# Product-key experts: the sums of first and second key scores made by GpSimd instead of VectorE

## The chip, the cores and the metric

The kernel runs on one core of one Trainium2 chip. A core has five engines that run side by side and meet only at semaphores: TensorE (PE in the profile, with its weight loads as PEld), VectorE (DVE), ScalarE (ACT), GpSimd (POOL) and SyncE (SP). The metric is the device time of one execution in microseconds (us), lower is better.

## The reference

The program is a stack of four layers of cross attention and feed-forward networks on a stream x of 2 x 1024 tokens of width 256. The change touches only the feed-forward part of layer 2, a layer of experts that are looked up by product keys (HEADS = 8, NUM_KEYS = 64, K = 16):

```python
q = (x_norm @ wq).reshape(B, T, HEADS, 2, DIM_KEY)
sim = jnp.einsum('bthpd,hkpd->pbthk', q, keys)
s1, i1 = jax.lax.top_k(sim[0], K)
s2, i2 = jax.lax.top_k(sim[1], K)
all_scores = (s1[..., :, None] + s2[..., None, :]).reshape(B, T, HEADS, K * K)
final_scores, pk = jax.lax.top_k(all_scores, K)
final_idx = jnp.take_along_axis(all_idx, pk, axis=-1)
hidden = jnp.einsum('btd,bthkd->bthk', x_norm, expert_down[final_idx])
hidden = jax.nn.gelu(hidden, approximate=False) * jax.nn.relu(final_scores)
out = jnp.einsum('bthk,bthkd->btd', hidden, expert_up[final_idx])
```

## The kernel before

`product_key_experts` works on 16 tiles of 128 tokens (TILES), a token to a partition. It gathers nothing. For each tile it computes all 4096 hidden units densely and multiplies them by a dense matrix of weights, which is zero where an expert isn't among the best 16 of a head.

The weights of a tile are made so. `ranks` (VectorE) takes the best 16 of 64 scores on both sides of each head into `best`, by max, match_replace, max, and then the indices of the first side by max_index. `bounds` (VectorE) adds the few pairs of ranked scores that can be among the best 16 of a head (seven small sums into `pairs`), ranks them, and leaves the 16th score, slightly lowered, in `least`. `values(t, half)` (VectorE) then makes, for each head, the table `value[:, half, h]` of 16 x 32 numbers: a best first score plus each of 32 second scores. It is written by a sum (tensor_tensor, L1683) and gated in place by a scalar_tensor_tensor (L1688), which keeps it where it is at least `least` and sets it to zero elsewhere. These two are called "add" and "gate" below. There are 8 heads and 2 halves of the second keys, so 16 adds and 16 gates a tile, in batches of four adds and four gates.

TensorE turns each half of `value` once all its eight gates are done (`turn_values`, L1509), four transposes to a PSUM bank, and ScalarE copies them to `valueT` (L1605). `hot_rows` (VectorE) makes one-hot rows of the first keys (L1698), TensorE multiplies them with `valueT` to weights (`weights`, L1522), VectorE multiplies the hidden units by these (`weigh`, L1705), and TensorE projects the result (`project`, L1532).

Each engine runs a list in fixed order. TensorE's for a tile is: first half of the hidden units (L1495), scores of the next tile (L1474, L1487), the transpose of the key numbers (L1501), then the 16 fills of transposed values with the other hidden units between them, the weights, the projection. VectorE's is: ranks, bounds, `leave` of the tile before (L1711), values of half 0, values of half 1, three `hot_rows`, and then `weigh` and `hot_rows` in turns. Two PSUM banks serve all fills. GpSimd does two powers on a 128x16 tile at the start of this stage (L1565, L1567) and nothing after them.

`s.link(ins)` makes VectorE wait until `ins` is complete; with a second argument it raises that semaphore after the wait.

Of the kernel before, what the change touches and what calls it, by code (L numbers as in the profile page):

```python
# [21 lines left out]
ALU = mybir.AluOpType  # L22
# [3 lines left out]
P = 128  # L26
B, S, D = 2, 1024, 256
TILES = B * S // P
# [1366 lines left out]
def product_key_experts(nc, g, dram):  # L1395

    HEADS, KEYS, TOP = 8, 64, 16
    SIDES = 2 * HEADS
    ROWS = HEADS * TOP
    HALF = KEYS // 2  # L1400
    PAIRS = ((0, 1, 16), (1, 1, 8), (2, 1, 5), (3, 1, 4), (4, 1, 3), (5, 3, 2), (8, 8, 1))
    NPAIRS = sum(n * width for _, n, width in PAIRS)
    CHUNK = 16
    CHUNKS = P // CHUNK
    RING = 3
    VT_FILLS, HID_FILLS, SIM_FILLS = KEYS // 4, HALF // 4, 2
    FILLS = HID_FILLS + SIM_FILLS + VT_FILLS
    ps = g.ps
    with ExitStack() as ctx:
        st = Stage(nc, ctx, "pk")  # L1410
# [7 lines left out]
        sims, rest = st.sb("sims", [P, 2, SIDES, KEYS]), st.sb("rest", [P, SIDES, KEYS])  # L1418
        best = st.sb("best", [P, SIDES, TOP])
        index = st.sb("index", [P, HEADS, TOP], U32)  # L1420
        number, numberT = st.sb("number", [P, ROWS]), st.sb("numberT", [P, P])
        pairs, top, least = st.sb("pairs", [P, HEADS, NPAIRS]), st.sb("top", [P, HEADS, TOP]), st.sb("least", [P, HEADS])
        value = st.sb("value", [P, 2, HEADS, TOP, HALF])
# [11 lines left out]
            hot_ready, weight_ready, weighted, y_ready, tile_done = (st.sem(n) for n in (  # L1435
                "row_ready", "xT_psum_ready", "xT_ready", "filled", "emptied", "number_ready", "numberT_psum_ready",
                "numberT_ready", "value_ready", "hot_ready", "weight_ready", "weighted", "y_ready", "tile_done"))
        W, WORK, XT, Y = 0, 4, 6, 7
        WBUF = 4
        NUMBER = D  # L1440
# [2 lines left out]
        @block.sync  # L1443
        def _(sp):
            sp.dma_start(wqT, dram["L2_ffn_wqT"]).then_inc(keys_loaded, 16)
            sp.dma_start(keysT, dram["L2_ffn_keysT"]).then_inc(keys_loaded, 16)
            sp.dma_start(gain[:], dram["L2_ffn_norm"]).then_inc(gain_loaded, 16)
            sp.dma_start(iota[:], dram["iota64"].partition_broadcast(P)).then_inc(iota_loaded, 16)
            sp.dma_start(down[:].rearrange("p c j e -> p c (j e)"), dram["L2_ffn_down"].rearrange("(c p) e -> p c e", p=P))\
                .then_inc(down_loaded, 16)  # L1450
            sp.dma_start(up[:].rearrange("p j d -> p (j d)"), dram["L2_ffn_up"]).then_inc(up_loaded, 16)
# [15 lines left out]
        number_of = {what: n for n, what in enumerate(order)}  # L1467

        @block.tensor
        def _(pe):  # L1470
# [74 lines left out]
            for t in range(TILES):  # L1545
                for kind, _, k in tile_fills(t):
                    if kind == "hidden":
                        hidden_units(t, k)
                    elif kind == "value":
                        if k == 0:  # L1550
                            turn_number(t)
                        turn_values(t, k)
                    elif k == 0:
                        turn_x(t + 1)
                        similarities(t + 1)
                weights(t)
                if t == 0:
                    pe.wait_ge(up_loaded, 16)
                project(t)

        @block.gpsimd
        def _(pool):
            half_power = g.minus_half[:, 0:1].broadcast_to([P, TILES])
            pool.wait_ge(var_ready, 1)
            nc.gpsimd.tensor_tensor(rstd[:], power[:], half_power, ALU.pow).then_inc(rstd_ready, 1)  # L1565
            pool.wait_ge(second_ready, 1)
            nc.gpsimd.tensor_tensor(scale[:], power[:], half_power, ALU.pow).then_inc(second_rstd_ready, 1)  # L1567

        @block.scalar
        def _(act):  # L1570
# [40 lines left out]
            for t in range(TILES):  # L1611
                for kind, _, k in tile_fills(t):
                    if kind == "hidden":
                        hidden_units(t, k)
                    elif kind == "value":
                        if k == 0:
                            turned_number(t)
                        turned_values(t, k)
                    elif k == 0:
                        turned_x(t + 1)  # L1620
                        similarities(t + 1)

        @block.vector
        def _(dve):
            s = Steps(dve, steps_done)
            ranked = best[:].rearrange("p (h s) k -> p h s k", s=2)
# [7 lines left out]
            def ranks(t):  # L1634

                dve.wait_ge(emptied, number_of["sims", t, SIM_FILLS - 1] + 1)
                for k in range(SIDES):
                    last = nc.vector.max(best[:, k, 0:8], sims[:, t % 2, k, :])
                s.link(last)
                for k in range(SIDES):  # L1640
                    last = nc.vector.match_replace(rest[:, k, :], best[:, k, 0:8], sims[:, t % 2, k, :], MASKED)
                s.link(last)
                for k in range(SIDES):
                    last = nc.vector.max(best[:, k, 8:16], rest[:, k, :])
                for h in range(HEADS):
                    nc.vector.max_index(index[:, h, 0:8], best[:, 2 * h, 0:8], sims[:, t % 2, 2 * h, :])
                s.link(last)
                for h in range(HEADS):
                    last = nc.vector.max_index(index[:, h, 8:16], best[:, 2 * h, 8:16], rest[:, 2 * h, :])
                s.link(last)  # L1650
                if t:
                    dve.wait_ge(numberT_psum_ready, t)
                nc.vector.tensor_copy(number[:], index[:].rearrange("p h a -> p (h a)")).then_inc(number_ready, 1)
# [20 lines left out]

            def values(t, half):

                if t:
                    dve.wait_ge(filled, number_of["value", t - 1, (half + 1) * (VT_FILLS // 2) - 1] + 1)
                keys = sims[:, t % 2].rearrange("p (h s) k -> p h s k", s=2)[:, :, 1, half * HALF:(half + 1) * HALF]
                for h0 in range(0, HEADS, 4):  # L1680
                    heads = slice(h0, h0 + 4)
                    for h in range(h0, h0 + 4):
                        last = nc.vector.tensor_tensor(value[:, half, h], ranked[:, h, 0, :].unsqueeze(2).broadcast_to([P, TOP, HALF]),  # L1683
                                                       keys[:, h].unsqueeze(1).broadcast_to([P, TOP, HALF]), ALU.add)
                    s.link(last)
                    for h in range(h0, h0 + 4):
                        part = value[:, half, h].rearrange("p a k -> p (a k)")
                        nc.vector.scalar_tensor_tensor(out=part, in0=part, scalar=least[:, h:h + 1], in1=part,  # L1688
                                                       op0=ALU.is_ge, op1=ALU.mult).then_inc(value_ready, 1)

            def hot_rows(n):
                k = n % CHUNKS
# [21 lines left out]
            for t in range(TILES):  # L1714
                last = nc.vector.bn_stats(stats[:, t, :], g.x[:, t, :])
            s.link(last)
            for t in range(TILES):
                last = nc.vector.bn_aggr(agg[:, t, :], stats[:, t, :])
# [14 lines left out]
            for t in range(TILES):  # L1733
                if t < TILES - 1:
                    take_row(t + 1)
                ranks(t)
                bounds(t)
                if t:
                    leave(t - 1)
                for half in range(2):  # L1740
                    values(t, half)
                for k in range(RING):
                    hot_rows(CHUNKS * t + k)
                for k in range(CHUNKS):
                    weigh(CHUNKS * t + k)
                    if k + RING < CHUNKS:
                        hot_rows(CHUNKS * t + k + RING)
# [584 lines left out]
def attention_layer(layer):  # L2332
    def stage(nc, g, dram):
        cross_attention(nc, g, dram, layer)
    return stage


STAGES = [(1, linear_attention), (2, sign_network), (3, attention_layer(1)), (4, expert_layer_1), (5, attention_layer(2)), (6, product_key_experts), (7, attention_layer(3)),
          (8, transformer_layer_3)]

# [104 lines left out]
```

## Time and profile before

| | |
|---|---|
| median of 3 runs | 3370.19 us (3363.88 to 3384.74) |
| profiled execution | 3390.26 us, span 3388.4 us |
| TensorE busy / VectorE busy / GpSimd busy | 2803.0 / 2131.7 / 305.7 us |
| mean granted TensorE clock | 0.908 of full speed |
| stage of product-key experts, first to last tile | about 1222 to 2305 us of the span |
| one middle tile of it | 67.5 us |

The span is the time from the first to the last instruction of the profiled execution; the profiled execution's own time is 1.9 us above its span and 20.1 us above the median. Busy times are sums of instructions; a wait is charged to the instruction of another engine that ended it.

### The profile page before, as it was taken

The numbers are of one execution on the slowest core, as the hardware profiler recorded it, in microseconds if no ns is written. First come the engines' busy times: TensorE is split into PE (matmuls) and PEld (weight loads), VectorE is DVE, ScalarE is ACT, GpSimd is POOL, SyncE is SP. The second block draws the span as 40 slices with busy tenths as digits, with TensorE's granted clock in tenths as the row PEclk, the third lists the DMA queues.
The fourth block names the chain that finished last, engine by engine and source line by source line (L and its number), as shares of the span: only waits on it lengthen the run. The fifth ranks groups of instructions, "written<-read, shape, count | busy, mean of one in ns | idle before, by whom it ended". The sixth has DMA issues, their size and how long they took to land. (4 is left out here: it accounts for less than half of the span.)

```text
span 3388.4 us, 57762 instructions
## 1 busy us (share of the span) xinstructions
PE 2803.0 (83%) x23906; PEld 2353.9 (69%) x23906; DVE 2131.7 (63%) x5564; ACT 1090.7 (32%) x2036; POOL 305.7 (9%) x276
## 2 busy tenths in 40 slices
PE   5997985999679869999999999886785488885995
PEld 3885774999647658878887888786673244445995
DVE  4335565777555557787788678865575556626774
ACT  3222221666322221122112212221231145542663
POOL 0000001344100000000000000001000000001552
PEclk8997996999869979999999999998897679976998
DMA  2000002556300030000000000001000300002664
GB/s 61 1 1 16 1 1 84 196 207 214 123 13 1 1 131 2 2 2 2 2 2 1 2 2 1 2 2 52 1 1 13 115 28 30 30 4 96 211 211 156
DMA packets 59107, 171.10 MB, mean 50 GB/s; under 512 B 14171, under 2 KB 39774, under 8 KB 52446
## 3 DMA queue, kind: packets, MB, share of 16 engines
q0 software_dynamic: 15456, 110.90, 9.4%
q1 hardware_dynamic: 43390, 56.51, 5.0%
q8 instruction: 189, 3.10, 0.4%
q14 instruction: 72, 0.59, 0.1%
HBM read 140.91 MB, written 26.21 MB: 49 GB/s over the span
## 5 line engine op out<-in xcount | busy, mean ns | idle before, releaser
L1264 PE MATMUL ps<-ex_xT,ex_parts 128*115 128x256 f32 (+1 forms) x2760 | 356.4, 286 | 19.1 <-DVE ex_parts L1352 15.8
L1264 PEld LDWEIGHTS ps<-ex_xT,ex_parts 128*115 128x115 f32 (+1 forms) x2760 | 338.9, 185 | 23.8 <-issue 19.6
L1522 PE MATMUL ps<-pk_valueT,pk_hot 128*64 128x32 f32 x8192 | 307.4, 263 | 11.0 <-ACT pk_valueT L1605 11.0
L1522 PEld LDWEIGHTS ps<-pk_valueT,pk_hot 128*64 128x64 f32 x8192 | 305.0, 154 | 14.0 <-ACT pk_valueT L1605 14.0
L1591 ACT ACTIVATE pk_hidden<-ps 128x512 f32<-128x512 f32 x128 | 76.4, 597 | 689.9 <-PE ps L1495 689.9
L1495 PE MATMUL ps<-pk_xT,pk_down 128*128 128x128 f32 x2048 | 248.7, 279 | 6.6 <-ACT pk_valueT L1605 6.6
L2195 DVE TENSOR_REDUCE ah_partial<-ps 128x8 f32<-128x1024 f32 (+2 forms) x192 | 178.4, 955 | 115.6 <-PE ps L2069 113.5
L1495 PEld LDWEIGHTS ps<-pk_xT,pk_down 128*128 128x128 f32 x2048 | 238.2, 193 | 14.0 <-ACT pk_valueT L1605 12.6
L1705 DVE TENSOR_TENSOR pk_hidden<-pk_hidden,ps 128x512 f32<-128x512 f32 x128 | 88.1, 688 | 250.4 <-PE ps L1522 250.4
L1532 PE MATMUL ps<-pk_up,pk_hidden 128*128 128x256 f32 x1024 | 225.3, 381 | 12.7 <-DVE pk_hidden L1705 12.7
L392 PE MATMUL ps<-xa_values_w,xa_probsT 128*128 128x256 f32 x960 | 226.1, 392 | 3.2 <-ACT xa_probsT L441 3.2
L367 PE MATMUL ps<-xa_scores_w,xa_xT 128*128 128x462 f32 (+1 forms) x864 | 215.4, 390 | 11.2 <-DVE xa_xT L472 11.2
L1532 PEld LDWEIGHTS ps<-pk_up,pk_hidden 128*128 128x128 f32 x1024 | 193.3, 190 | 40.7 <-DVE pk_hidden L1705 14.1
L1509 PE MATMUL ps<-g_ident,pk_value 128*128 128x128 f32 x1024 | 162.3, 292 | 60.9 <-DVE pk_value L1688 38.9
L392 PEld LDWEIGHTS ps<-xa_values_w,xa_probsT 128*128 128x128 f32 x960 | 184.2, 196 | 33.9 <-ACT xa_probsT L441 5.2
L1352 DVE TENSOR_TENSOR ex_parts<-mx_raw,ex_parts 128x690 fp32r<-128x690 f32 (+4 forms) x253 | 203.7, 852 | 5.2 <-ACT ex_parts L1307 4.2
L1509 PEld LDWEIGHTS ps<-g_ident,pk_value 128*128 128x128 f32 x1024 | 132.0, 194 | 90.9 <-DVE pk_value L1688 50.0
L2155 ACT ACTIVATE ah_probs<-ps 128x1024 f32<-128x1024 f32 (+1 forms) x160 | 145.6, 938 | 153.8 <-PE ps L2088 153.4
L1307 ACT ACTIVATE ex_parts<-mx_raw 128x690 fp32r<-128x690 f32 (+4 forms) x253 | 177.1, 761 | 54.9 <-PEq L137 54.9
L1280 PE MATMUL ps<-ex_parts,ex_h_parts 115*128 115x256 f32 (+1 forms) x1380 | 183.2, 282 | 2.7 <-DVE ex_h_parts L1375 2.7
L1688 DVE SCALAR_TENSOR_TENSOR pk_value<-pk_value,pk_least 128x512 f32<-128x512 f32 x256 | 175.4, 748 | 2.3
L367 PEld LDWEIGHTS ps<-xa_scores_w,xa_xT 128*128 128x128 f32 x864 | 157.9, 208 | 26.5 <-issue 10.8
(337 smaller groups left out, 4569.5 us busy)
## 6 DMA issues: line engine op xcount, KB each, us to landing
ex_results<-result SPq DMA_DIRECT2D x32, 256.0 KB, 2.9
q_parts<-ph_qkT SPq DMA_DIRECT2D x12, 512.0 KB, 4.1
ah_q<-q_parts SPq DMA_DIRECT2D x32, 192.0 KB
normal<-rt_rows SPq DMA_DIRECT2D x2, 2048.0 KB, 7.6
pk_down<-in_L_ffn_down SPq DMA_DIRECT2D x1, 4096.0 KB, 18.4
pk_up<-in_L_ffn_up SPq DMA_DIRECT2D x1, 4096.0 KB
ah_k<-k_parts SPq DMA_DIRECT2D x16, 192.0 KB
g_x<-in_x SPq DMA_DIRECT2D x1, 2048.0 KB
```

Source lines behind the costliest of these rows:

```text
L367: last = nc.tensor.matmul(out, xT[:, n % 2, left, c, :], scores_w[:, right, b, c, cols], start=(c + left + right == 0), stop=(full and (c, ...
L392: last = nc.tensor.matmul(ps[:, OUT, 0:D], probsT[0:w, n % 2, c, :], values_w[0:w, n // TB, c, :], start=(c == 0), stop=(c == HKC - 1))
L1264: last = nc.tensor.matmul(ps[0:R, bank, j * SLOTS:(j + 1) * SLOTS], parts[:, b % 2, left, w:w + R], xT[:, b % 2, right, k, :], start=(k + ...
L1280: last = nc.tensor.matmul(ps[:, Y + n, 0:D], h_parts[0:R, u % 2, left, j * SLOTS + n * P:j * SLOTS + (n + 1) * P], parts[0:R, b % 2, right ...
L1307: nc.scalar.activation(parts[:, b % 2, 0, start:start + size], raw[:, b % 2, start:start + size], ACT.Copy)\
L1352: nc.vector.tensor_tensor(parts[:, b % 2, 1, start:start + size], raw[:, b % 2, start:start + size], parts[:, b % 2, 0, start:start + size ...
L1495: last = nc.tensor.matmul(ps[:, bank, n * P:(n + 1) * P], down[:, c, 4 * k + n, :], xT[:, t % 2, c, :], start=(c == 0), stop=(c == DC - 1))
L1509: last = nc.tensor.transpose(ps[:, bank, n * P:(n + 1) * P], value[:, half, :, :, 4 * own + n].rearrange("p h a -> p (h a)"), g.ident[:])
L1522: last = nc.tensor.matmul(ps[half * KEYS:(half + 1) * KEYS, W + n % WBUF, i * HALF:(i + 1) * HALF], hot[:, n % RING, i, :], valueT[:, half ...
L1532: last = nc.tensor.matmul(ps[:, Y, 0:D], hidden[:, j, :], up[:, j, :], start=(j == 0), stop=(j == HALF - 1))
L1688: nc.vector.scalar_tensor_tensor(out=part, in0=part, scalar=least[:, h:h + 1], in1=part, op0=ALU.is_ge, op1=ALU.mult).then_inc(value_ready, 1)
L2195: return nc.vector.tensor_reduce(partial[:, n % 2, sort, :, p, t], src, AX_X, ALU.max)
```

## The change

The 256 adds leave VectorE and are issued by GpSimd, as the same tensor_tensor on the same data. GpSimd waits for `best_ready`, which VectorE raises when the second max of `ranks` is complete, so ahead of the max_index operations and of `bounds`, and then makes all 16 adds of the tile one after another, with `value_added` raised by each. VectorE's gates each wait for their own add. The link that stood behind the first eight max_index operations stands ahead of them now.

```diff
+        best_ready, value_added = st.sem("best_ready"), st.sem("value_added")
...
             nc.gpsimd.tensor_tensor(scale[:], power[:], half_power, ALU.pow).then_inc(second_rstd_ready, 1)
+            first_best = best[:].rearrange("p (h s) k -> p h s k", s=2)[:, :, 0, :]
+            for t in range(TILES):
+                pool.wait_ge(best_ready, t + 1)
+                for half in range(2):
+                    if t:
+                        pool.wait_ge(filled, number_of["value", t - 1, (half + 1) * (VT_FILLS // 2) - 1] + 1)
+                    keys = sims[:, t % 2].rearrange("p (h s) k -> p h s k", s=2)[:, :, 1, half * HALF:(half + 1) * HALF]
+                    for h in range(HEADS):
+                        nc.gpsimd.tensor_tensor(value[:, half, h], first_best[:, h].unsqueeze(2).broadcast_to([P, TOP, HALF]),
+                                                keys[:, h].unsqueeze(1).broadcast_to([P, TOP, HALF]), ALU.add).then_inc(value_added, 1)
...
                 for k in range(SIDES):
                     last = nc.vector.max(best[:, k, 8:16], rest[:, k, :])
+                s.link(last, best_ready)
                 for h in range(HEADS):
                     nc.vector.max_index(index[:, h, 0:8], best[:, 2 * h, 0:8], sims[:, t % 2, 2 * h, :])
-                s.link(last)
                 for h in range(HEADS):
                     last = nc.vector.max_index(index[:, h, 8:16], best[:, 2 * h, 8:16], rest[:, 2 * h, :])
...
             def values(t, half):
-                if t:
-                    dve.wait_ge(filled, number_of["value", t - 1, (half + 1) * (VT_FILLS // 2) - 1] + 1)
-                keys = sims[:, t % 2].rearrange("p (h s) k -> p h s k", s=2)[:, :, 1, half * HALF:(half + 1) * HALF]
-                for h0 in range(0, HEADS, 4):
-                    heads = slice(h0, h0 + 4)
-                    for h in range(h0, h0 + 4):
-                        last = nc.vector.tensor_tensor(value[:, half, h], ranked[:, h, 0, :].unsqueeze(2).broadcast_to([P, TOP, HALF]),
-                                                       keys[:, h].unsqueeze(1).broadcast_to([P, TOP, HALF]), ALU.add)
-                    s.link(last)
-                    for h in range(h0, h0 + 4):
-                        part = value[:, half, h].rearrange("p a k -> p (a k)")
-                        nc.vector.scalar_tensor_tensor(out=part, in0=part, scalar=least[:, h:h + 1], in1=part,
-                                                       op0=ALU.is_ge, op1=ALU.mult).then_inc(value_ready, 1)
+                for h in range(HEADS):
+                    part = value[:, half, h].rearrange("p a k -> p (a k)")
+                    dve.wait_ge(value_added, HEADS * (2 * t + half) + h + 1)
+                    nc.vector.scalar_tensor_tensor(out=part, in0=part, scalar=least[:, h:h + 1], in1=part,
+                                                   op0=ALU.is_ge, op1=ALU.mult).then_inc(value_ready, 1)
```

VectorE, behind the bound of a tile, before:

```order
L1671 MAX pk_top<-pk_pairs 128x8 x8
L1673 TENSOR_SCALAR pk_least<-pk_top 128x8
L1683 TENSOR_TENSOR pk_value<-pk_best,pk_sims 128x512 x4
L1688 SCALAR_TENSOR_TENSOR pk_value<-pk_value,pk_least 128x512 x4
L1683 TENSOR_TENSOR pk_value<-pk_best,pk_sims 128x512 x4
L1688 SCALAR_TENSOR_TENSOR pk_value<-pk_value,pk_least 128x512 x4
L1683 TENSOR_TENSOR pk_value<-pk_best,pk_sims 128x512 x4
L1688 SCALAR_TENSOR_TENSOR pk_value<-pk_value,pk_least 128x512 x4
L1683 TENSOR_TENSOR pk_value<-pk_best,pk_sims 128x512 x4
L1688 SCALAR_TENSOR_TENSOR pk_value<-pk_value,pk_least 128x512 x4
L1698 TENSOR_TENSOR pk_hot<-pk_numberT,pk_iota 128x1024 x3
```

and now, the same place from the seven small sums of `bounds` (here L1671) on:

```order
L1671 TENSOR_TENSOR pk_pairs<-pk_best 128x8x6
L1671 TENSOR_TENSOR pk_pairs<-pk_best 128x8x8
L1676 MAX pk_top<-pk_pairs 128x8 x8
L1679 MATCH_REPLACE pk_pairs<-pk_top,pk_pairs 128x50 x8
L1682 MAX pk_top<-pk_pairs 128x8 x8
L1684 TENSOR_SCALAR pk_least<-pk_top 128x8
L1691 SCALAR_TENSOR_TENSOR pk_value<-pk_value,pk_least 128x512 x16
L1701 TENSOR_TENSOR pk_hot<-pk_numberT,pk_iota 128x1024 x3
```

The 16 gates now stand in one row on VectorE with no add between them. GpSimd, the whole stage, before and now (two fences):

```order
L1561 UNCONDITIONAL_BRANCH
L1565 TENSOR_TENSOR pk_rstd<-pk_power,g_minus_half 128x16
L1567 TENSOR_TENSOR pk_scale<-pk_power,g_minus_half 128x16
L1409 UNCONDITIONAL_BRANCH
L136 ISA
```

```order
L1562 UNCONDITIONAL_BRANCH
L1566 TENSOR_TENSOR pk_rstd<-pk_power,g_minus_half 128x16
L1568 TENSOR_TENSOR pk_scale<-pk_power,g_minus_half 128x16
L1577 TENSOR_TENSOR pk_value<-pk_best,pk_sims 128x512 x256
L1409 UNCONDITIONAL_BRANCH
```

The 256 adds of the 16 tiles stand on GpSimd, which had nothing there.

## Rows read from the trace of the kernel before

**Rows 1.** The page's first part: busy time and share of each engine.

```profile
PE 2803.0 (83%) x23906; PEld 2353.9 (69%) x23906; DVE 2131.7 (63%) x5564; ACT 1090.7 (32%) x2036; POOL 305.7 (9%) x276
```

**Rows 2.** Windows: stretch, length, busy PE, PEld, DVE, ACT, POOL; granted clock, DMA.

```profile
1495.00:1560.00 65.00, 59.30 (x770) 53.41 (x768) 48.81 (x170) 15.35 (x29) 0.00 (x0) 1.00 0.01 2
...
2210.00:2275.00 65.00, 57.23 (x754) 53.47 (x755) 50.95 (x186) 12.92 (x24) 0.00 (x0) 0.97 0.01 2
```

**Rows 3.** Waits of the stage, 1235 to 2290: total, times, longest.

```profile
PE ps L1509 <- DVE pk_value L1688: 38.9, 30, 14.7
```

**Rows 4.** Timeline of TensorE: start, length, instruction, idle before it and its releaser.

```profile
1248.06 1.97 PE L1509 MATMUL ps<-g_ident,pk_value 128*128 128x128 f32 x8 [14.67 <-DVE pk_value L1688]
...
1518.38 0.27 PE L1501 MATMUL ps<-g_ident,pk_number 128*128 128x128 f32 x1
1519.14 1.16 PE L1509 MATMUL ps<-g_ident,pk_value 128*128 128x128 f32 x8 [0.48 <-DVE pk_value L1688]
...
1522.42 0.60 PE L1509 MATMUL ps<-g_ident,pk_value 128*128 128x128 f32 x4
...
1527.90 0.71 PE L1509 MATMUL ps<-g_ident,pk_value 128*128 128x128 f32 x4 [0.25 <-ACT pk_hidden L1591]
1529.50 1.17 PE L1509 MATMUL ps<-g_ident,pk_value 128*128 128x128 f32 x8 [0.89 <-DVE pk_value L1688]
...
1539.67 19.44 PE L1522 MATMUL ps<-pk_valueT,pk_hot 128*64 128x32 f32 x512 [0.69 <-ACT pk_valueT L1605]
...
2258.04 1.97 PE L1509 MATMUL ps<-g_ident,pk_value 128*128 128x128 f32 x8 [5.07 <-DVE pk_value L1688]
...
2262.33 0.60 PE L1509 MATMUL ps<-g_ident,pk_value 128*128 128x128 f32 x4
```

**Rows 5.** Timeline of VectorE in the same middle tile.

```profile
1497.98 2.13 DVE L1644 MAX8 pk_best<-pk_rest 128x8 f32<-128x64 f32 x16
...
1503.39 0.98 DVE L1660 TENSOR_TENSOR pk_pairs<-pk_best 128x128 f32<-128x128 f32 x7
...
1508.03 0.17 DVE L1673 TENSOR_SCALAR pk_least<-pk_top 128x8 f32<-128x8 f32 x1
...
1508.64 2.49 DVE L1683 TENSOR_TENSOR pk_value<-pk_best,pk_sims 128x512 f32<-128x512 f32 x4
...
1526.71 2.74 DVE L1688 SCALAR_TENSOR_TENSOR pk_value<-pk_value,pk_least 128x512 f32<-128x512 f32 x4
```

**Rows 6.** Groups by line and shape: count, busy us, mean ns, idle before.

```profile
L1683 DVE TENSOR_TENSOR pk_value<-pk_best,pk_sims 128x512 f32<-128x512 f32 x208 | 129.5, 686 | 0.0
L1688 DVE SCALAR_TENSOR_TENSOR pk_value<-pk_value,pk_least 128x512 f32<-128x512 f32 x208 | 142.5, 748 | 1.9
...
L1567 POOL TENSOR_TENSOR pk_scale<-pk_power,g_minus_half 128x16 f32<-128x16 f32 x1 | 2.9, 2894 | 0.7 <-DVE pk_power L1725 0.7
...
L651 POOL MEMSET fc_values<- 128x2048 f32 x1 | 1.8, 1807 | 0.0
L652 POOL MEMSET xa_values_w<- 128x512 f32 x3 | 1.6, 526 | 0.0
...
L122 POOL TENSOR_TENSOR sn_rstd_head<-sn_power_head,g_minus_half 128x4 f32<-128x4 f32 x1 | 1.0, 1006 | 40.9 <-DVE sn_power_head L110 40.9
```

**Rows 7.** Timelines of GpSimd and VectorE in the expert stage, 640 to 646.

```profile
640.39 1.00 POOL L1235 DMA_INDIRECT result<-ex_y,mx_slots  x1 [0.96 <-ACT ex_y L1323]
641.69 1.41 POOL L1235 DMA_INDIRECT result<-ex_y,mx_slots  x1 [0.30 <-issue]
...
644.70 1.15 POOL L1223 DMA_INDIRECT ex_xblk<-normal,mx_slots  x1 [0.30 <-issue]
```

```profile
641.37 1.67 DVE L1352 TENSOR_TENSOR ex_parts<-mx_raw,ex_parts 128x690 fp32r<-128x690 f32 x2
...
644.33 0.69 DVE L1375 TENSOR_TENSOR ex_h_parts<-ex_h,ex_h_parts 115x512 fp32r<-115x512 f32 x1 [0.70 <-ACT ex_h_parts L1336]
645.00 1.67 DVE L1352 TENSOR_TENSOR ex_parts<-mx_raw,ex_parts 128x690 fp32r<-128x690 f32 x2
```

## The prediction

> **What bounds the kernel now.** I read the busy shares first: TensorE is busy for 83% of the span, VectorE for 63%, GpSimd for 9% [rows 1]. That is an average over eight stages, so the next view is the window of one middle tile of the stage that the change touches: 59.3 of 65 us on TensorE, 48.8 on VectorE, nothing on GpSimd, at the full granted clock of 1.00 [rows 2]. TensorE bounds the tile, and VectorE can only matter where TensorE waits for it. The waits of the stage say where and how much: TensorE sat idle 38.9 us in 30 waits before L1509, the transposes of the values, until the last gate of VectorE was done, and the longest was 14.7 us [rows 3]. The timeline splits this sum [rows 4]. In the first tile TensorE has nothing else to do and waits 14.67 us; in the last tile 5.07 us; in each of the 14 tiles between it waits 0.48 us for half 0 (1519.14) and 0.89 us for half 1 (1529.50), 1.37 in all, and 14 x 1.37 + 14.67 + 5.07 = 38.9. So in a middle tile TensorE and VectorE reach the values almost together. A change that makes VectorE earlier can win at most these 1.37 us a tile; one that makes the values later is paid nearly in full, since behind the last transposes the weights start as soon as ScalarE has copied (1539.67). This is a lopsided bet: little to gain, and no slack on the other side.
>
> **What is removed.** VectorE loses 16 adds a tile of 686 ns each [rows 6]; four of them take 2.49 us [rows 5], so one is issued every (2.49 - 0.686) / 3 = 0.60 us, and a tile is relieved of some 9.9 us with the links between the batches. The gates stay: (2.74 - 0.748) / 3 = 0.664 us each [rows 5, 6], 10.6 us for sixteen. The moved link costs nothing: one wait of VectorE is taken away and one put in. All other instructions of all engines keep their places.
>
> **What is added.** GpSimd starts when the second max of the ranks is complete, at 1500.1 in the tile shown (1497.98 + 2.13), some 8.5 us before VectorE makes its first add today (1508.64) [rows 5]. It has 16 adds to make. What one takes there no row shows. The nearest are GpSimd's fills: 128x512 in 526 ns and 128x2048 in 1807 ns, so 0.834 ns an element and 0.10 us fixed, for one stream written and none read; and its powers, 1006 ns for 4 elements and 2894 for 16, so 0.38 us fixed for a tensor_tensor [rows 6] (the rest of a power is its arithmetic and says nothing of an add). An add reads two streams and writes one. If the two reads follow each other and the write is hidden, it takes 2 x 427 + 100 = 0.95 us; if all three streams follow each other and the larger fixed cost counts, 3 x 427 + 375 = 1.66 us. I take the middle, 1.30 us, and keep both ends. It cannot be below VectorE's 0.60 by these rows.
>
> Taken by itself that rate would do. Half 0 would be added at 1500.2 + 8 x 1.30 = 1510.6, half 1 at 1521.0; the gates would run from 1508.7 without adds between them and be done with half 0 at 1514.0 and with half 1 at about 1521.7, while TensorE comes for half 0 at 1518.65 (1518.38 + 0.27) and, that having been in time, for half 1 at 1528.1 (1527.90 + 0.71 less today's first wait of 0.48) [rows 4].
>
> **The shared way to the data.** The question is whether GpSimd's adds and VectorE's operations with two inputs in SBUF can run at the same time. The trace has one place that speaks of it [rows 7]. GpSimd's indirect DMA takes 1.00 us when it starts at 640.39. The same operation started at 641.69, 0.3 us behind the start of two VectorE additions with two SBUF inputs (641.37, two in 1.67 us, so until 643.04), takes 1.41 us and ends at 643.10, just behind them. The one at 644.70 takes 1.15 us and ends at 645.85, where the first of the two additions from 645.00 ends. The VectorE additions keep their length. So GpSimd is held up by VectorE's two-input operations, even for work that moves little data; the price for an add, and whether VectorE is held up in its turn by an add that came first, the trace does not show. The gate has `value` as both of its tensor inputs, and the seven small sums of `bounds` read `best` twice, so both are of the kind that held GpSimd up.
>
> The Trainium skill, in "SBUF — State Buffer", section "Who interferes with whom", states this as a rule: a VectorE instruction with two SBUF inputs contends with a GpSimd instruction that reads SBUF, and whichever starts first keeps the shared interface for its whole length while the other is blocked. The rows above agree as far as they go. By this rule the adds and the gates of a tile are laid end to end; by the view that the engines are independent they overlap fully, and the sum would be a gain of some 30 us instead of a loss.
>
> I take it that they exclude each other, in either direction. Then one tile's work on the shared way is 16 adds x 1.30 = 20.8 us, the seven small sums 0.98 us, and 16 gates x 0.664 = 10.6 us, together 32.4 us. It starts at 1500.2 with the first add and has no gap (GpSimd always has an add ready, and near the end each gate waits for its add), so the last gate is done at 1532.6. Today it is done at 1526.71 + 2.74 = 1529.45. If VectorE, whose instructions stand closer together, keeps the way once it has it, half 0 comes first: its gates start at about 1509 and need 5.3 us and one or two adds in between, so half 0 is ready near 1517, ahead of TensorE's 1518.65. TensorE then arrives for half 1 at 1528.1 and waits until 1532.65. **That is 4.5 us of waiting a tile instead of 1.37, or +3.15 us a tile.** What cover is gone: nothing else of VectorE is near the path; its three `hot_rows` follow at 1532.6 and take 3.5 us, and the weights start only 10.2 us behind the transposes of half 1.
>
> There is a second term. In the last tile TensorE waited 5.07 us, and its first transposes then took 1.97 us instead of 1.16; from there to the next group it needed 4.29 us (2258.04 to 2262.33) instead of 3.28 (1519.14 to 1522.42) [rows 4], and the window's granted clock is 0.97 instead of 1.00 [rows 2]. A wait of 4.5 us a tile is nearly as long, so I charge 1.0 us a tile for the clock.
>
> **The sum.** Middle tiles: 14 x (3.15 + 1.0) = 58 us. First tile, which lies 271.1 us ahead of the one shown (1248.06 against 1519.14): the last gate would be ready at 1532.6 - 271.1 = 1261.5, and TensorE, which comes to half 1 9.5 us behind half 0 at the full clock and some 11 us behind it at the lower one, wants it near 1259.5, so +2. Last tile, 738.9 us behind: 1532.6 + 738.9 = 2271.5 against 2258.04 + 9.5 + 1.0 = 2268.5, +3. Together +63 us, against the profiled execution's 3390.3: 3453 us. That execution lies 20 us above the median of the runs, so the median of the changed kernel is forecast at 3370 + 63 = **3433 us**. The bounds of the add's price move it like this: at 0.95 us the tile's shared work is 26.8 us, the last gate is done at 1527.0, and the change wins what an independent GpSimd would win; at 1.66 us it is 38.2 us, and a tile loses 8.9 us, the kernel some 150.
>
> The Trainium skill gives a price for such an add, in "GPSIMD Engine Reference", section "Performance versus the Vector engine": 4497 ns for 2048 fp32 elements at some 2.6 cycles an element, which gives an estimate of 1.1 to 1.2 us for 512. With 1.2 the sum would be 30.8 us of shared work and +1.6 us a tile, some +40 us in all. No run here shows it yet.
>
> **The rivals.**
>
> First, **no exclusion between the engines** (or an add of 1.0 us or less): the values are always in time. Each middle tile wins 1.37 us, the first and last some 5 us each, since half 0 is ready 5.1 us earlier: 19 + 10 + 1 for the last tile's clock = 30 us. 3340 us. For it: no VectorE row of [rows 7] is longer for a GpSimd operation beside it. Against it: GpSimd's rows are. This is the side of "not slower", and it decides where the shared work falls below 1528.1 - 1500.2 = 27.9 us, which is an add of 1.02 us.
>
> Second, **the engines take strict turns.** Each of the seven small sums of `bounds` waits for an add. The first waits for the third add, until 1504.1, and six more cost 1.44 us each, so the sums end near 1512.9 instead of 1504.4, `least` comes at 1516.7, and the first gate must wait for the thirteenth add, until 1518.1. The gates of half 0 and the last three adds take 9.2 us: half 0 is ready at 1527.3 instead of 1519.1, +8.2, less the wait at half 1 that is gone, +7.3 a tile, with the clock 8.3. 14 x 8.3 + 16 for the ends = +132: 3502 us. For it: VectorE links between its steps and gives the way up there. Against it: the seven sums stand 0.14 us apart and need no link.
>
> Third, **GpSimd is too slow by itself.** With c the price of an add and nothing excluded, half 1 is late from 1500.2 + 16 c + 0.75 > 1528.1, so c > 1.70. At 2.0 a tile would lose 3.5 us and 1 for the clock: 3370 + 70 = 3440 us. This is above my upper bound, so it is unlikely.
>
> That the change does not do what it says can be left out: the adds stand on GpSimd's list and none on VectorE's.
>
> **How the numbers follow.** The forecast's case (exclusion, VectorE first) 0.42; strict turns 0.15; too slow by itself 0.06; no exclusion or a cheap add 0.27; exclusion with an add near 1.05 to 1.15, which ends between 3350 and 3404 us, 0.10. The range reaches from 3340 (the 30 us of gain are its full possible size) to 3510, which takes in strict turns; the add at 1.66 us with exclusion (3520) is left out. One per cent, which is about what a measurement of this kernel can tell from no change, is 34 us. Faster by more would need more than every wait for the gates: 0.04. Within it: 0.35. Slower: 0.61.
>
> **What the changed profile would show.** L1577 on GpSimd, 256 times, with starts about 1.3 us apart before 1503 of such a tile and further apart behind it. The gates' records or their spacing on VectorE stretched from 0.664 us to about 1.3 to 2 us, with GpSimd's add as what ended the idle time in half 1. Waits of TensorE before the transposes of about 4 to 5 us, 14 times, at half 1 and not at half 0 (at half 0 if turns are strict), and a granted clock below 1.00 in the middle tiles' windows. The small sums of `bounds` take longer than 0.98 us. If the waits before L1509 are gone altogether and the gates stay 0.664 us apart, the exclusion is wrong; if adds are 2 us apart with VectorE idle, the price of the add is.

## The result and the profile after

| | before | changed |
|---|---|---|
| median of 3 runs | 3370.19 us | 3417.07 us (3409.96 to 3435.89) |
| ratio | | 1.0149, 95% interval 1.0082 to 1.0215 |
| profiled execution | 3390.26 us, span 3388.4 | 3435.89 us, span 3433.9 |
| mean granted TensorE clock | 0.908 | 0.902 |

The change costs 47 us, 1.5%. A second measurement beside the experiments gave 1.0143 (1.0116 to 1.0170). The forecast was 3433 us, slower.

The stage accounts for all of it. From the first bn_stats to the last `leave` of the stage it took 1121.5 us before (1191.14 to 2312.61) and takes 1169.9 us now (1185.94 to 2355.86), 48.4 more, and the spans differ by 45.5. The page's first part, to be read against [rows 1]:

```profile
PE 2823.5 (82%) x23906; PEld 2375.3 (69%) x23906; DVE 2090.4 (61%) x5308; ACT 1094.4 (32%) x2036; POOL 564.2 (16%) x532
```

TensorE issues the same 23906 matmuls and is busy 20.5 us longer, 25.9 us longer within the stage (1031.7 against 1005.9) and some 5 us shorter in the others: those of the stage ran at a lower clock. The windows of two middle tiles (length, busy times, then the granted clock) show 0.98 and 0.95, where every middle window before had 1.00, as the first of [rows 2]:

```profile
1510.00:1580.00 70.00, 63.02 (x781) 56.88 (x781) 48.77 (x172) 15.52 (x29) 16.20 (x17) 0.98 0.01 2
...
1650.00:1720.00 70.00, 63.40 (x775) 57.20 (x774) 47.50 (x161) 15.75 (x29) 14.90 (x16) 0.95 0.01 2
```

The other part is waiting. The wait that answers to [rows 3]:

```profile
PE ps L1510 <- DVE pk_value L1691: 65.7, 16, 16.7
```

It is 26.8 us longer and there are 16 of these waits where there were 30: one a tile instead of two. TensorE's timeline has them, and answers to [rows 4]:

```profile
1244.74 1.97 PE L1510 MATMUL ps<-g_ident,pk_value 128*128 128x128 f32 x8 [16.70 <-DVE pk_value L1691]
...
1524.24 0.27 PE L1502 MATMUL ps<-g_ident,pk_number 128*128 128x128 f32 x1
1527.51 1.97 PE L1510 MATMUL ps<-g_ident,pk_value 128*128 128x128 f32 x8 [2.99 <-DVE pk_value L1691]
...
2300.17 1.97 PE L1510 MATMUL ps<-g_ident,pk_value 128*128 128x128 f32 x8 [7.58 <-DVE pk_value L1691]
```

A middle tile now waits 3.0 us for half 0 and not at all for half 1. 14 of them at 2.96 and the two ends make the 65.7. Now VectorE in the same tile, against [rows 5]:

```profile
1503.85 2.12 DVE L1655 MAX8 pk_best<-pk_rest 128x8 f32<-128x64 f32 x16
...
1509.36 0.89 DVE L1664 CAST pk_number<-pk_index 128x128 f32<-128x128 uint32 x1
1510.17 7.15 DVE L1671 TENSOR_TENSOR pk_pairs<-pk_best 128x128 f32<-128x128 f32 x7
...
1520.98 0.30 DVE L1684 TENSOR_SCALAR pk_least<-pk_top 128x8 f32<-128x8 f32 x1
1521.32 0.48 DVE L1714 SCALAR_TENSOR_TENSOR g_x<-ps,g_gates,g_x 128x256 f32<-128x256 f32 x1
1521.72 11.03 DVE L1691 SCALAR_TENSOR_TENSOR pk_value<-pk_value,pk_least 128x512 f32<-128x512 f32 x16
```

and GpSimd:

```profile
1506.11 16.15 POOL L1577 TENSOR_TENSOR pk_value<-pk_best,pk_sims 128x512 f32<-128x512 f32 x16 [55.28 <-DVEq L70]
```

GpSimd makes its 16 adds in 16.15 us, 1.01 us apart. The seven small sums of the bound, 0.98 us of work before, take 7.15 us: each waits for one add. The adds themselves are all but done (1522.26) when the gates begin, and the 16 gates take 11.03 us, hardly more than 16 x 0.664: the forecast had them stretched by adds, but hardly an add was left to meet them. So VectorE was relieved of 10 us of adds and given 6.2 us of waiting inside seven tiny instructions ahead of the gates; and half 0, which earlier had only its own eight adds ahead of it, now comes behind all sixteen.

The cast ahead of the sums takes 0.89 us and the sums start 0.81 us behind it, where before it took 0.23 us and they started 0.14 us behind it. And the moved link is not free. Before, VectorE's first instruction behind the second max, and the cast:

```profile
1500.03 0.07 DVE L1646 MATCH_VALUE_LOAD pk_index<-pk_best,pk_sims 128x8 f32 x1
...
1503.25 0.23 DVE L1653 CAST pk_number<-pk_index 128x128 f32<-128x128 uint32 x1
```

Now, the same first instruction:

```profile
1506.12 0.09 DVE L1658 MATCH_VALUE_LOAD pk_index<-pk_best,pk_sims 128x8 f32 x1
```

It started 0.08 us ahead of the recorded end of the second max (1500.11) before, since the link stood further down, where that max was long done; now it starts 0.15 us behind that end (1505.97), and the cast comes 3.39 us behind the max instead of 3.14.

### The profile page after: what moved, and what is told of

Its sections match the earlier page's. It is cut to its first block and busy times, and to the rows that moved or that the text cites. A ratio compares the mean times of both kernels' runs of the same rounds, so it can differ in the third digit from the quotient of the medians.

```text
span 3433.9 us, 57794 instructions
## 1 busy us (share of the span) xinstructions
PE 2823.5 (82%) x23906; PEld 2375.3 (69%) x23906; DVE 2090.4 (61%) x5308; ACT 1094.4 (32%) x2036; POOL 564.2 (16%) x532
## 5 line engine op out<-in xcount | busy, mean ns | idle before, releaser
L1577 POOL TENSOR_TENSOR pk_value<-pk_best,pk_sims 128x512 f32<-128x512 f32 x256 | 260.5, 1054 | 835.1 <-DVEq L70 835.1
L1496 PE MATMUL ps<-pk_xT,pk_down 128*128 128x128 f32 x2048 | 266.6, 291 | 1.4 <-ACT pk_valueT L1616 1.2
L1496 PEld LDWEIGHTS ps<-pk_xT,pk_down 128*128 128x128 f32 x2048 | 255.1, 204 | 7.4 <-ACT pk_valueT L1616 5.4
L1510 PE MATMUL ps<-g_ident,pk_value 128*128 128x128 f32 x1024 | 172.6, 304 | 88.2 <-DVE pk_value L1691 65.7
L1510 PEld LDWEIGHTS ps<-g_ident,pk_value 128*128 128x128 f32 x1024 | 140.4, 196 | 118.8 <-DVE pk_value L1691 73.9
L1616 ACT ACTIVATE pk_valueT<-ps 128x512 f32<-128x512 f32 x256 | 148.5, 596 | 107.2 <-PE ps L1510 106.6
```

The costliest lines, as they stand in the source:

```text
L1496: last = nc.tensor.matmul(ps[:, bank, n * P:(n + 1) * P], down[:, c, 4 * k + n, :], xT[:, t % 2, c, :], start=(c == 0), stop=(c == DC - 1))
L1510: last = nc.tensor.transpose(ps[:, bank, n * P:(n + 1) * P], value[:, half, :, :, 4 * own + n].rearrange("p h a -> p (h a)"), g.ident[:])
L1577: nc.gpsimd.tensor_tensor(value[:, half, h], first_best[:, h].unsqueeze(2).broadcast_to([P, TOP, HALF]), keys[:, h].unsqueeze(1).broadcast ...
```

## The experiments

Each stands beside runs of the kernel before on the same chip (3373.05 us for the first four, 3374.77 for the others); ratios are with 95% intervals. A tile's times are counted from the end of the second max of `ranks`, "M". TensorE comes for half 0 at about M + 18.5 us, and for half 1 at M + 28.0 us where it had no wait at half 0.

**Contention alone: adds into a spare buffer.** VectorE's operations are those of the kernel before, with the link moved as in the changed one. The edit also makes `ranks` of the next tile and ScalarE's next scores wait until the adds have read their inputs (not shown below); no such wait stands among the waits of the trace.

```diff
+        spare = st.sb("spare", [P, 2, TOP, HALF])
...
+                pool.wait_ge(best_ready, t + 1)
...
+                        nc.gpsimd.tensor_tensor(spare[:, n % 2], first_best[:, h].unsqueeze(2).broadcast_to([P, TOP, HALF]),
+                                                keys[:, h].unsqueeze(1).broadcast_to([P, TOP, HALF]), ALU.add).then_inc(value_added, 1)
...
                 for k in range(SIDES):
                     last = nc.vector.max(best[:, k, 8:16], rest[:, k, :])
+                s.link(last, best_ready)
```

> The kernel before, untouched in what VectorE does, plus GpSimd making the same 16 adds a tile from the same point (second max of the ranks complete) into a spare buffer that nobody reads; so contention alone, without any gate waiting for an add. Strict turns on a shared way: the seven small sums take about 7.1 us instead of 1.0, the cast 0.9 instead of 0.2, so half 0 comes some 7 us later than before; TensorE waits about 8.5 us a tile before the transposes instead of 1.4; some +130 us, near 3500 us. No exclusion (the loss of the change is only that gates wait for slow adds): nothing changes, 3370 us.

Measured: 3489.43 us, ratio 1.0348 (1.0316 to 1.0380), 116 us slower. Timeline of VectorE and of TensorE:

```profile
1535.16 0.89 DVE L1669 CAST pk_number<-pk_index 128x128 f32<-128x128 uint32 x1
1535.98 7.16 DVE L1676 TENSOR_TENSOR pk_pairs<-pk_best 128x128 f32<-128x128 f32 x7
...
1547.53 2.90 DVE L1699 TENSOR_TENSOR pk_value<-pk_best,pk_sims 128x512 f32<-128x512 f32 x4
```

```profile
1558.43 1.97 PE L1511 MATMUL ps<-g_ident,pk_value 128*128 128x128 f32 x8 [8.11 <-DVE pk_value L1704]
```

No gate waits for these adds, and still the small sums take 7.16 us; TensorE's waits for the gates sum to 148.1 us instead of 38.9, which is 109 of the 116 us. This loss is contention, with no gate that depends on a slow engine. It also splits the change into its two halves: GpSimd working there costs 116 us, VectorE relieved of the adds gives some 70 back.

**Writes only: fills instead of adds.** Against the kernel with the spare adds; the loops around the lines shown change with them.

```diff
-                        nc.gpsimd.tensor_tensor(spare[:, n % 2], first_best[:, h].unsqueeze(2).broadcast_to([P, TOP, HALF]),
-                                                keys[:, h].unsqueeze(1).broadcast_to([P, TOP, HALF]), ALU.add).then_inc(value_added, 1)
+                for n in range(32 * t, 32 * t + 32):
+                    nc.gpsimd.memset(spare[:, n % 2], 0.0).then_inc(value_added, 1)
```

> As the spare adds, but GpSimd makes 32 fills of 128x512 a tile (0.53 us each, 17 us, as long as the 16 adds), which write and read nothing. If what excludes the engines is the way by which both read: VectorE's small sums keep their 1.0 us and the time is that of before, 3370 us within 1%. If any GpSimd work in the data memory excludes two-input VectorE work: each small sum waits for a fill (about 4 us a tile more), some +60 us, near 3430 us.

Measured: 3381.74 us, ratio 1.0036 (1.0014 to 1.0057). VectorE's timeline:

```profile
1501.53 0.60 DVE L1664 CAST pk_number<-pk_index 128x128 f32<-128x128 uint32 x1
1501.67 0.98 DVE L1671 TENSOR_TENSOR pk_pairs<-pk_best 128x128 f32<-128x128 f32 x7
...
1506.31 0.51 DVE L1684 TENSOR_SCALAR pk_least<-pk_top 128x8 f32<-128x8 f32 x1
```

The small sums are back at 0.98 us with GpSimd as busy as before. What holds these sums, with two inputs in SBUF, is GpSimd reading, not GpSimd working. The rest of 9 us was not expected. TensorE waits 8.8 us longer in all, 1.07 us a tile at half 0 instead of 0.48, since VectorE comes to its first add at M + 9.11 instead of M + 8.53. Of these 0.58 us the moved link has 0.25, and the tensor_scalar of `least`, which has one input, has 0.33 (0.51 us instead of 0.17). The cast's record is longer too (0.60 instead of 0.23), but the sums start 0.14 us behind it as before. The Trainium skill has both ("SBUF — State Buffer", section "Who interferes with whom"): two-input operations contend only with GpSimd instructions that read SBUF, while a cast or a tensor_scalar in a two-port mode contends with any. The lengths above agree; no row shows in which mode the cast and the tensor_scalar ran.

**Small sums first.** The changed kernel, with the seven sums moved from `bounds` to the place ahead of the release of GpSimd.

```diff
+                s.link(last)
+                at = 0
+                for a, n, width in PAIRS:
+                    out = pairs[:, :, at:at + n * width].rearrange("p h (a b) -> p h a b", a=n)
+                    last = nc.vector.tensor_tensor(out, ranked[:, :, 0, a:a + n].unsqueeze(3).broadcast_to([P, HEADS, n, width]),
+                                                   ranked[:, :, 1, 0:width].unsqueeze(2).broadcast_to([P, HEADS, n, width]), ALU.add)
+                    at += n * width
                 s.link(last, best_ready)
...
             def bounds(t):
-                at = 0
-                for a, n, width in PAIRS:
...
-                s.link(last)
```

> The changed kernel with the seven small sums of the bound made before GpSimd is released, so they meet no add. The gates then start some 10 us behind the second max instead of 15.8 us, with about 7 adds still to come. If the loss sits in the small sums alone and VectorE keeps the way once it has it: half 0 is ready near 16 us and half 1 near 28 us behind the second max, TensorE wants them at 18.6 and 28.0, so hardly a wait: about 3345 us. If gates and adds take strict turns: half 0 needs its 8 gates and the 7 adds, ready near 22.8 us, TensorE waits 4 us a tile, no better than the changed kernel: 3420 to 3440 us.

Measured: 3397.02 us, ratio 1.0089 (1.0059 to 1.0119), between the two theories and on neither. The timelines of VectorE, GpSimd and TensorE, and one pair in single instructions:

```profile
1502.18 0.99 DVE L1660 TENSOR_TENSOR pk_pairs<-pk_best 128x128 f32<-128x128 f32 x7
...
1511.84 16.56 DVE L1691 SCALAR_TENSOR_TENSOR pk_value<-pk_value,pk_least 128x512 f32<-128x512 f32 x16
```

```profile
1503.30 19.24 POOL L1577 TENSOR_TENSOR pk_value<-pk_best,pk_sims 128x512 f32<-128x512 f32 x16 [48.91 <-DVEq L70]
```

```profile
1523.15 1.16 PE L1510 MATMUL ps<-g_ident,pk_value 128*128 128x128 f32 x8 [2.46 <-DVE pk_value L1691]
```

```profile
1513.80 1.49 POOL L1577 TENSOR_TENSOR pk_value<-pk_best,pk_sims 128x512 f32<-128x512 f32 x1
1514.31 1.53 DVE L1691 SCALAR_TENSOR_TENSOR pk_value<-pk_value,pk_least 128x512 f32<-128x512 f32 x1
```

The sums are cured (0.99 us) and the gates start at M + 9.7 us instead of M + 15.7. But now the gates meet the adds and take strict turns with them: gate records of 1.53 us instead of 0.75, add records of 1.49 instead of 1.04, and one of each every 1.455 us (1512.85 to 1514.31; alone they are 0.664 and 1.01 apart, 1.67 together, so about 0.2 us of a pair overlaps). It is not one tile that both read which makes them meet: the add reads `best` and `sims`, the gate `value` and `least`; and max_index, which reads `best` and `sims` while the adds do, keeps its 0.22 us. The eight gates of half 0 carry the adds of half 1 through with them, and half 0 is ready at M + 20.9. TensorE waits 2.46 us a tile. Curing the sums moved the collision and hardly made it smaller: half 0 is 0.6 us earlier than in the changed kernel. Two things brought 20 us: TensorE waited 56.8 us instead of 65.7, and at 2.46 us a tile the granted clock of the middle windows was 1.00 again. In the profiles the second is the larger: the stage takes 1136.8 us, 33 less than in the changed kernel (27 less than in its second profile), and only 9 of them are waits:

```profile
1510.00:1580.00 70.00, 63.33 (x798) 57.29 (x798) 49.96 (x182) 16.00 (x30) 21.10 (x19) 1.00 0.01 2
```

**Split: GpSimd adds half 0 only.** With the small sums first.

```diff
-                for half in range(2):
+                for half in range(1):
...
-                for half in range(2):
-                    values(t, half)
+                gates(t, 0)
+                values(t, 1)
```

`gates` is the changed kernel's `values`, and `values` that of the kernel before.

> Small sums before the release, and GpSimd makes only the adds of half 0; VectorE makes those of half 1 itself, as before. The 8 adds (8 x 1.01 us) run beside max_index, max and match_replace, which read one input. Half 0 is then gated at about 15.2 us and half 1 at 25.6 us behind the second max, both ahead of TensorE (18.6 and 28.0). If one-input VectorE work is not excluded: all waits of TensorE before the transposes are gone but for the ends, 30 us below before, 3340 us. If GpSimd's adds also slow one-input work: half 0 comes at 18 us or later, 3370 us or more.

Measured: 3336.74 us, ratio 0.9907 (0.9874 to 0.9939), and with five rounds:

> The split once more, with more rounds: 0.9% below before, about 3338 us. All waits but those of the first and the last tile were gone, so no more is to be had at this place.

Measured: 3344.10 us, ratio 0.9913 (0.9891 to 0.9934). The waits of TensorE for the gates:

```profile
PE ps L1510 <- DVE pk_value L1691: 10.2, 2, 9.1
```

These are in the first and in the last tile (9.05 and 1.17 us), and the last tile has another of 0.9 us at half 1; the middle tiles have none. GpSimd's 8 adds take 8.07 us beside max_index, max and match_replace, which keep their lengths: these cost and pay nothing. The cast (0.89 us) and the tensor_scalar of `least` (0.42) are lengthened here too, so one input alone does not keep an operation free of GpSimd. This version beats both kernels.

**Half 1 held back: all 16 adds on GpSimd, the last eight later.** The kernel with the small sums first, and one wait:

```diff
                 for half in range(2):
+                    if half:
+                        pool.wait_ge(value_ready, HEADS * (2 * t + 1))
```

> Small sums first, all 16 adds still on GpSimd, but those of half 1 are held back until the 8 gates of half 0 are done. In the kernel with the small sums first, add and gate taking turns were seen 1.455 us apart. So by strict turns: half 0 is gated without a turn at about 15 us behind the second max, half 1 in 8 turns at 15.3 + 11.6 = 27 us, both ahead of TensorE (18.6 and 28.0): the waits before the transposes are gone, about 3340 us, as with the split. If it is GpSimd's share of the work and not the place of the adds that costs: half 1 comes late, 3370 us or more.

Measured: 3343.12 us, ratio 0.9904 (0.9885 to 0.9924). VectorE's and GpSimd's timelines:

```profile
1504.70 10.91 DVE L1693 SCALAR_TENSOR_TENSOR pk_value<-pk_value,pk_least 128x512 f32<-128x512 f32 x8 [1.16 <-POOL pk_value L1579]
...
1551.96 2.13 DVE L1657 MAX8 pk_best<-pk_rest 128x8 f32<-128x64 f32 x16
...
1563.79 5.38 DVE L1693 SCALAR_TENSOR_TENSOR pk_value<-pk_value,pk_least 128x512 f32<-128x512 f32 x8
```

```profile
1555.24 8.09 POOL L1579 TENSOR_TENSOR pk_value<-pk_best,pk_sims 128x512 f32<-128x512 f32 x8 [40.84 <-DVEq L70]
1569.25 10.78 POOL L1579 TENSOR_TENSOR pk_value<-pk_best,pk_sims 128x512 f32<-128x512 f32 x8 [5.92 <-DVE pk_value L1693]
```

The same work on the same engines as in the small-sums-first kernel, and 1.9% of time between them on one added wait. Half 0 is gated alone in 5.38 us and ready at M + 15.1; half 1 takes its turns afterwards (the first row, of the tile before, 65.6 us earlier: 1515.61 is M + 27.1) and is still before TensorE's M + 28.0. TensorE's waits for the gates sum to 13.2 us, in four waits of the first and the last tiles. This too beats both kernels, as much as the split does. The amount of shared work is not what costs here, its order is.

**Split, small sums where they were.**

> The split (GpSimd adds half 0, VectorE half 1) with the small sums where they were, behind max_index, so that they meet GpSimd's adds. Strict turns: at the first small sum 3 adds are done and 5 are left, so five sums wait an add of 1.0 us each, and the cast 0.7: the gates of half 0 start some 5 us later than in the split, half 0 is ready near 19.9 us and half 1 near 30 us behind the second max; TensorE waits about 2 us a tile: 3370 to 3385 us. If the small sums cost nothing: 3340 us like the split.

Measured: 3358.95 us, ratio 0.9960 (0.9939 to 0.9981), 16 us below before and about 15 above the split. It is under the expected range: the small sums take 4.46 us, 3.5 more, since GpSimd has only eight adds and is done at the fifth sum, so that four sums wait and not five, and the cast, which I had counted as extra, is as long in the split. The gates start 3.2 us later than in the split, not 5; half 0 is in time and TensorE waits 0.86 us for half 1. So the small sums are worth 15 us with 8 adds beside them.

```profile
1559.28 8.13 POOL L1577 TENSOR_TENSOR pk_value<-pk_best,pk_sims 128x512 f32<-128x512 f32 x8 [58.42 <-DVEq L70]
```

```profile
1563.35 4.46 DVE L1671 TENSOR_TENSOR pk_pairs<-pk_best 128x128 f32<-128x128 f32 x7
```

**The changed kernel again.**

> The changed kernel once more, beside the others on one chip: 1.0 to 1.8% above before, about 3415 us.

Measured: 3417.73 us, ratio 1.0143 (1.0116 to 1.0170); its waits before the transposes are 66.0 us, and the granted clock of the middle windows is 0.98 throughout. Its stage takes 1163.8 us, 42.4 more than before: 27.1 of waits, and 15.2 that go with slower matmuls (TensorE is busy 19.4 us longer in it).

## Why the prediction was right, and where it was not

The sign, the size (47 us measured, 63 forecast) and the cause (the engines exclude each other) held. The way there did not hold in two of its steps, and their errors went against each other: that the number comes so near is luck.

**What bounds, and the lopsided bet: right.** The most to be won was put at 30 us, and the two kernels that remove the waits of the middle tiles win 31 to 36 us in their medians.

**"The moved link costs nothing": wrong, but small.** It costs 0.25 us a tile (the cast at M + 3.39 instead of M + 3.14, and the same in the kernel with fills).

**The add's price: mis-sized.** Forecast 1.30 us (0.95 to 1.66), measured 1.01. The Trainium skill's price from "GPSIMD Engine Reference", section "Performance versus the Vector engine" (4497 ns for 2048 elements, an estimate of 1.1 to 1.2 us here), was nearer.

**Exclusion: right, read off one pattern of three GpSimd records [rows 7].** The adds into a spare buffer show it by itself. So the engines do not meet only at semaphores, as the first section says.

**"VectorE keeps the way once it has it": wrong.** This is the step that failed. The second rival, strict turns, was right in its mechanism: each of the seven small sums waits for an add (7.15 us; the rival worked out 9.5 with the dearer add), and half 0 is late, not half 1. The forecast's own case with an add of 1.01 would have given 27.8 us of shared work, within the 27.9 that TensorE leaves, so no loss at all. And the rival at 1.30 us gave 3502 us. Only the right order with the right price gives what was measured: the gates begin 7.2 us later (M + 15.7 instead of VectorE's first add at M + 8.5: small sums 6.2, cast 0.7, the moved link 0.25, `least` 0.1), half 0 then takes 5.7 us instead of 10.4, so it comes 2.5 us later, and the wait at half 1 (0.89) is gone: +1.6 us a tile. In all the waits cost 26.8 us more, where the forecast had 49 (14 x 3.15 and 5 for the ends).

**The clock term: right in kind, and larger in its share.** Forecast 14 us of 63; 26.8 us are waits and the remaining 21.6 of the stage's 48.4 go with the slower matmuls (TensorE busy +25.9 in the stage). In the second profile of the changed kernel it is 15.2 of 42.4, so a third to nearly a half of the loss. I took it from the last tile's 5.07 us wait. The runs show it already at waits of 3.0 us (windows of 0.98 and 0.95) and not at 2.46 (1.00). That these waits cause it was not tested apart from them; the kernel with the small sums first, which has the shorter wait and the full clock, is the one comparison; a window of 0.98 alone does not say why the clock fell, and this stays open.

**Rival one, no exclusion: refuted** by the spare adds. Its other condition, an add so short that the work laid end to end fits (1.02 us by the prediction), was met with 1.01 us, and the gain that it promised did not come: the order of the work, and not its sum, decided. **Rival three, too slow by itself: refuted**: the adds end before they are needed.

## What to carry to other kernels

When work goes from VectorE to GpSimd, list what VectorE does meanwhile, instruction by instruction, and ask of each whether it has two inputs in SBUF, or is a cast or a tensor_scalar (here the cast held VectorE up 0.7 us a tile beside adds). The small ones are the dear ones: a 0.14 us sum waits a whole 1.0 us GpSimd instruction, and seven in a row wait seven times. Then place GpSimd's instructions beside work that keeps its length there, here max, match_replace and max_index, and let the rest come when nobody is in a hurry for VectorE; eight adds in the right place gave 0.9%, sixteen with the last eight held back 1.0%, and sixteen in the wrong place cost 1.5%. And when a consumer wants the work in two halves, a producer that runs ahead into the second half while the first is being finished takes turns with it: one wait that held it back was worth 1.9%.

## What was not expected of the hardware

- Add and gate in turns are 1.455 us apart, against 1.01 + 0.664 = 1.67 alone: they take turns, and yet about 0.2 us of a pair overlaps.
- A cast and a tensor_scalar with one input in SBUF were lengthened by fills that only write: 0.23 to 0.60 us and 0.17 to 0.51 us. Beside adds the cast took 0.89 us. Only beside adds did it hold up what stands behind it.
- The granted clock told a wait of 2.46 us a tile (1.00) from one of 3.0 us (0.98 and 0.95) in the same sequence of work, and where it fell, the slower matmuls cost 15 to 22 us beside 27 us of added waiting.
